# A fused attention and feed-forward layer: the first batch's score operands laid out by the tensor engine, and row maxima taken eleven slots ahead

### Which function is being tuned?

```python
# x: (8, 512, 256); 32 query heads and 8 key heads of 8 features each
q, k, v = x @ Wq.T, x @ Wk.T, x @ Wv.T            # split into heads
q = q * cos + rotate_half(q) * sin                # the same for k
k, v = repeat(k, 4), repeat(v, 4)                 # over heads
attn = softmax(q @ k.T * 8 ** -0.5)
x = layernorm(x + (attn @ v) @ Wo.T)
h = silu(x @ w_gate) * (x @ w_up)                 # (8, 512, 1024)
h = keep_the_two_largest_of_each_four(h)
x = layernorm(x + h @ w_down)
```

### Which lines change?

The first batch's stacks are no longer laid out by DMA. POOL builds ten-odd selection matrices (`perm`, in room that the split weights take later) from the identity; PE multiplies them with the rounded and the remaining features into a PSUM bank, so that one bank holds one place of a stack, and ACT (the first key stack: DVE) copies it into the stack. For the first two chunks of features ACT rounds straight from PSUM and DVE subtracts from PSUM; the third (the other half of the query heads) is transposed only in the first slot of maxima and split by POOL. Three of the ten stack places are made ahead of the maxima, seven between them. The 56 constant products that stood ahead of the first maxima (FILL_WAIT) are gone. LEAD is 11. The splits of the maxima stand one slot later, their transposes two (mt0: slot 30, half 1), and SP sends the query half, then the maxima, then the keys, and loads xT ahead of the first maxima of a step.

```diff
--- before.py
+++ after.py
@@ -50,7 +50,7 @@
 CHUNKS = 3
 SCALE = HD ** -0.5
 EPS = 1e-5
-LEAD = 12
+LEAD = 11
 
 HALF = S // 2
 
@@ -73,11 +73,11 @@
 
 
 MB_USES = [
-    ((2, 0), "qkv2", "A"), ((3, 0), "qkv3", "A"), ((3, 1), "oT1", "F"), ((4, 1), "mt1", "B"),
+    ((2, 0), "qkv2", "A"), ((3, 0), "qkv3", "A"), ((3, 1), "oT1", "F"), ((6, 1), "mt1", "B"),
     ((8, 1), "xT1", "F"), ((9, 1), "pT0", "A"), ((10, 1), "ott0", "B"), ((11, 1), "pT1", "A"),
-    ((12, 1), "mt2", "B"), ((13, 1), "pT2", "A"), ((18, 0), "qkv0", "Z"),
-    ((19, 0), "qkv1", "Z"), ((19, 1), "oT0", "B"), ((20, 1), "mt3", "B"), ((24, 1), "xT0", "B"),
-    ((26, 1), "ott2", "B"), ((28, 1), "mt0", "M"),
+    ((13, 1), "pT2", "A"), ((14, 1), "mt2", "B"), ((18, 0), "qkv0", "Z"),
+    ((19, 0), "qkv1", "Z"), ((19, 1), "oT0", "B"), ((22, 1), "mt3", "B"), ((24, 1), "xT0", "B"),
+    ((26, 1), "ott2", "B"), ((30, 1), "mt0", "M"),
 ]
 
 
@@ -85,7 +85,7 @@
 
 
 
-FILL_START, FILL_QKV, FILL_WAIT, FILL_MAX, FILL_KEY = 20, 16, 56, 5, 6
+FILL_START, FILL_QKV, FILL_MAX, FILL_KEY = 20, 24, 5, 6
 
 QKV_SLOTS = [slot for (slot, _), name, _ in MB_USES if name.startswith("qkv")]
 
@@ -105,7 +105,7 @@
     q, m = n // 32, n % 32
     half, heads = q // 2, q % 2
     e = m // 4 % 4 * 2 + m % 4 // 2
-    return 2 * (m // 16) + m % 2, 4 * heads + e % 4, 2 * half + e // 4
+    return 2 * (m // 16) + m % 2, 4 * heads + e // 2, 2 * half + e % 2
 
 
 def max_bank(b, n):
@@ -117,6 +117,13 @@
 
     eight = slot // 4 % 4
     return 2 * eight + i % 2, i // 2, slot % 4, slot // 16
+
+
+
+
+PERM_Q, PERM_K = (0, 4), (8, 10)
+FIRST_STACKS = (("q", 0, None), ("k", 0, None), ("q", 1, None), ("q", 2, 0), ("q", 3, 2),
+                ("q", 4, 8), ("k", 1, 9), ("q", 5, 12), ("q", 6, 14), ("q", 7, 16))
 
 
 class Batch:
@@ -150,7 +157,9 @@
 
     for at, name, stage in MB_USES:
         if step.first == -1 and stage == "Z":
-            at = (at[0] + 3, at[1])
+            at = (at[0] + 7, at[1])
+        if step.first == -1 and name == "pT2":
+            at = (SLOTS - LEAD, 1)
         if at == (slot, half):
             yield name, stage
     for at, name, stage in MA_USES:
@@ -320,6 +329,10 @@
 
             return (mb, ps_o, ps_s[:, 0, :], ps_s[:, 1, :])[tt] if b.r is None and b.first == 0 else mb
 
+        def features_bank(b, u):
+
+            return ps_o if b.first == 0 and u == K0 else mb
+
         early_in = sem("early_in")
         wqkv_in = sem("wqkv_in")
         wqkv_laid = sem("wqkv_laid")
@@ -348,6 +361,10 @@
         first_k_step = sem("first_k_step")
 
         stack_in = [[sem(f"stack_in{half}{pair}") for pair in range(2)] for half in range(2)]
+        perm_zeroed = sem("perm_zeroed")
+        perm_set, perm_done = sem("perm_set"), sem("perm_done")
+        stack_copied = sem("stack_copied")
+        first_k_copied = sem("first_k_copied")
         scored = sem("scored")
         maxed = sem("maxed")
         max_split = sem("max_split")
@@ -400,6 +417,13 @@
         hid_last = prob[:, 0:4, :].rearrange("p n t -> p (n t)").rearrange("p (f t) -> p f t", f=8)
         mag_last = prob[:, 4:8, :].rearrange("p n t -> p (n t)").rearrange("p (f t) -> p f t", f=8)
 
+
+        perm = wgu_sb[:, 1, 1].rearrange("p k f m -> p (k f) m")
+
+        def stack_bank(n):
+
+            return (ps_s[:, 0, :], ps_s[:, 1, :])[n % 2]
+
         def end_bank(n):
 
             return (ps_m[:, 0, :], ps_m[:, 1, :], ps_m[:, 2, :], ps_s[:, 1, :])[n % 4]
@@ -449,8 +473,11 @@
 
             w = KV * HD if u == K0 else P
             eng.wait_ge(mb_read, mb_count(b.plus(-LAG["A"]), f"pT{u}"))
-            for pair in range(2):
-                eng.wait_ge(stack_in[u // Q1][pair], b.count(STACK_IN[u // Q1], 0))
+            if b.first == 1:
+                eng.wait_ge(perm_done, len(FIRST_STACKS))
+            if b.first > 1:
+                for pair in range(2):
+                    eng.wait_ge(stack_in[u // Q1][pair], b.plus(-1).count(STACK_IN[u // Q1], 0))
             eng.sem_inc(passed, 1)
             ops.tensor_copy(feat_hi[0:w, u, :], feat_T[0:w, u, :]).then_inc(high_cast, 1)
             eng.wait_ge(high_cast, b.count(CHUNKS, u + 1))
@@ -535,31 +562,26 @@
                 bA, bM, bB, bF = (step.plus(LAG[s]) for s in "AMBF")
                 if bF.real:
                     move_x(Unit(bF, 1), False)
-                if bB.real:
-                    move_maxima(step, bB, 1)
                 if bA.plus(1).real:
                     sp.wait_ge(mb_filled, mb_count(step, "qkv3"))
                     sp.dma_start(xT_sb[:], xT[bA.plus(1).index]).then_inc(xT_in, 16)
-                if bA.real:
-                    sp.wait_ge(stack_set, 2)
+                if bB.real:
+                    move_maxima(step, bB, 1)
+                if bA.real and bA.first > 0:
+                    sp.wait_ge(stack_set, 1)
                     sp.wait_ge(pv_done, bA.plus(-2).count(32, 32))
-                    if bA.first == 0:
-
-                        send_k(sp, bA, 0)
-                        send_q(sp, bA, 0, 1)
-                        send_k(sp, bA, 1)
-                    else:
-                        for pair in range(2):
-                            send_q(sp, bA, 0, pair)
-                        for pair in range(2):
-                            send_k(sp, bA, pair)
+                    for pair in range(2):
+                        send_q(sp, bA, 0, pair)
                 if bB.real:
                     move_maxima(step, bB, 2)
+                if bA.real and bA.first > 0:
+                    for pair in range(2):
+                        send_k(sp, bA, pair)
                 if bF.real:
                     move_x(Unit(bF, 0), True)
                 if bB.real:
                     move_x(Unit(bB, 0), False)
-                if bA.real:
+                if bA.real and bA.first > 0:
                     for pair in range(2):
                         send_q(sp, bA, 1, pair)
                 if bB.real:
@@ -589,8 +611,15 @@
             def max_scores(b, n):
 
                 g, place, qt = max_tile(n)
-                if n in (0, 16, 32, 48):
-                    pe.wait_ge(stack_in[n // 32][n // 16 % 2], b.count(STACK_IN[n // 32], STACK_IN[n // 32]))
+                if b.first == 0:
+                    if n == 0:
+                        pe.wait_ge(first_k_copied, 1)
+                    if n in (0, 4, 8, 12):
+                        pe.wait_ge(stack_copied, n // 4 + 1)
+                    if n in (32, 36, 40, 44):
+                        pe.wait_ge(stack_copied, (n - 32) // 4 + 6)
+                elif n in (0, 16, 32, 48):
+                    pe.wait_ge(stack_in[n // 32][n // 16 % 2], b.plus(-1).count(STACK_IN[n // 32], STACK_IN[n // 32]))
                 if n % 2 == 0:
                     pe.wait_ge(maxed, b.count(TILES, n - 1))
                 rows = slice(ROWS * g, ROWS * g + SCORE_ROWS)
@@ -633,7 +662,7 @@
                 last_outputs = name in ("ott1", "ott3")
                 if last_outputs:
                     pe.wait_ge(ma_read, ma_free(Unit(b, name == "ott3"), "ott"))
-                elif not (name.startswith("qkv") and b.r is None and b.first == 0):
+                elif not ((name.startswith("qkv") or name == "pT1") and b.first == 0):
                     pe.wait_ge(mb_read, mb_count(step, name) - 1)
                 if name.startswith("ott"):
                     g = int(name[3:])
@@ -685,7 +714,7 @@
                     at = 2 * P if u == K0 else P * (u // Q1)
                     w = KV * HD if u == K0 else P
                     for tt in range(TT):
-                        mm = nc.tensor.transpose(mb[0:w, tt * P:(tt + 1) * P], qk[:, tt, at:at + w], id_f[:])
+                        mm = nc.tensor.transpose(features_bank(b, u)[0:w, tt * P:(tt + 1) * P], qk[:, tt, at:at + w], id_f[:])
                 else:
                     q = int(name[2:])
                     pe.wait_ge(max_split, b.count(4, q + 1))
@@ -733,6 +762,23 @@
                 if k == 15:
                     mm.then_inc(ma_filled, 1)
 
+            def first_stack(n):
+
+                what, place, _ = FIRST_STACKS[n]
+                u = K0 if what == "k" else (Q0, Q1)[place // 4]
+                w = KV * HD + 1 if what == "k" else P
+                high, rest = (PERM_K[i] + place if what == "k" else PERM_Q[i] + place % 4 for i in range(2))
+                pe.wait_ge(perm_set, 1)
+                pe.wait_ge(split_made, u + 1)
+                if n == 3:
+                    pe.wait_ge(first_k_copied, 1)
+                elif n > 1:
+
+                    pe.wait_ge(stack_copied, 1 if n == 2 else n - 2)
+                nc.tensor.matmul(stack_bank(n), perm[0:w, high, :], feat_hi[0:w, u, :], start=True, stop=False)
+                w = min(w, KV * HD) if what == "k" else P
+                nc.tensor.matmul(stack_bank(n), perm[0:w, rest, :], feat_lo[0:w, u, :], start=False, stop=True).then_inc(perm_done, 1)
+
             def burst(step, slot, half):
 
 
@@ -753,12 +799,14 @@
```

(76 more changed lines are left out.)

### Where does the old version spend its time?

The page is one execution under the profiler, slowest core; times in us unless marked ns, Lnnn a source line. Parts: engine busy times, 40 slices in busy tenths (PEclk is TensorE's granted clock), DMA queues, the critical chain, the costliest instruction groups (busy, mean ns, idle before and its releaser), DMA issues.

```text
span 1087.0 us, 19812 instructions
## 1 busy us (share of the span) xinstructions
PE 1035.9 (95%) x7252; PEld 578.1 (53%) x7252; DVE 908.5 (84%) x1831; ACT 710.1 (65%) x1031; POOL 496.2 (46%) x733
## 2 busy tenths in 40 slices
PE   7998999999999999999999999999999999999997
PEld 6754445454555545454555545455554545455467
DVE  3787779899898989889898989989898988989267
ACT  2046667676677767676777766777676767676652
POOL 5513101846157451865237451765239261523325
PEclk8999999999999999999999999999999999999999
DMA  5401400041001400032001500023000410000000
GB/s 202 53 2 39 67 2 12 21 73 24 21 6 37 75 2 22 21 56 41 3 20 31 79 8 23 22 36 60 1 22 2 78 18 22 2 2 21 2 21 21
DMA packets 22385, 34.54 MB, mean 32 GB/s; under 512 B 3600, under 2 KB 12944, under 8 KB 21904
## 3 DMA queue, kind: packets, MB, share of 16 engines
q1 hardware_dynamic: 21904, 32.75, 15.2%
q10 hardware_dynamic: 384, 0.52, 0.2%
HBM read 12.29 MB, written 4.19 MB: 15 GB/s over the span
## 4 chain that ended last, share of the span: by engine, by line
PE 73%; ACT 19%; issue 4%; DVE 1%; POOL 1%; DMA 1%; SPq 0%; ACTq 0%; POOLq 0%; DVEq 0%
PE ps_s L611 21%; ACT prob L883 17%; PE ps_o L627 10%; PE ma L731 9%; PE ma L719 6%; PE ma L720 5%; PE ma L721 4%; PE mb L673 3%; PE ma L705 3%; PE ma L583 2%; PE ps_m L597 2%; PE mb L688 1%; PE mb L694 1%; PE mb L650 1%; PE mb L643 1%
## 5 line engine op out<-in xcount | busy, mean ns | idle before, releaser
L1044 DVE TENSOR_REDUCE row_max<-ps_m 128x1 f32<-128x512 f32 x1024 | 661.3, 683 | 111.3 <-PE ps_m L597 109.0
L883 ACT ACTIVATE prob<-ps_s 128x1024 f32<-128x1024 f32 x512 | 525.0, 1025 | 272.4 <-PE ps_s L611 261.3
L611 PE MATMUL ps_s<-q_stack,k_stack 26*128 26x512 f32 x1024 | 265.7, 494 | 34.5 <-ACT prob L883 24.8
L627 PE MATMUL ps_o<-prob,v_aug 128*32 128x512 f32 x2048 | 272.8, 605 | 0.0
L611 PEld LDWEIGHTS ps_s<-q_stack,k_stack 26*128 26x128 f32 x1024 | 104.4, 181 | 314.6 <-ACT prob L883 249.6
L597 PE MATMUL ps_m<-k_stack,q_stack 24*128 24x512 f32 x1024 | 257.0, 494 | 0.3
L719 PE MATMUL ma<-feat_rest,wgu_sb 128*128 128x256 f32 x472 | 144.8, 307 | 0.0
L720 PE MATMUL ma<-feat_high,wgu_sb 128*128 128x256 f32 x472 | 132.4, 281 | 0.0
L721 PE MATMUL ma<-feat_high,wgu_sb 128*128 128x256 f32 x472 | 132.1, 280 | 0.0
L731 PE MATMUL ma<-wd_sb,hid 128*128 128x256 f32 x448 | 115.4, 395 | 0.0
L719 PEld LDWEIGHTS ma<-feat_rest,wgu_sb 128*128 128x128 f32 x472 | 88.6, 188 | 29.1 <-DVE hid L1088 16.4
(11 more groups left out here) (184 smaller groups left out, 1217.8 us busy)
## 6 DMA issues: line engine op xcount, KB each, us to landing
q_stack<-feat_hi SPq DMA_DIRECT2D x124, 64.0 KB
xT_sb<-in_xT SPq DMA_DIRECT2D x8, 512.0 KB, 3.6
xr<-in_x SPq DMA_DIRECT2D x16, 256.0 KB, 2.9
q_stack<-feat_lo SPq DMA_DIRECT2D x62, 64.0 KB
out<-xr SPq DMA_DIRECT2D x15, 256.0 KB, 2.2
k_stack<-feat_hi SPq DMA_DIRECT2D x64, 32.0 KB
prob<-in_wg SPq DMA_DIRECT2D x1, 1024.0 KB, 6.2
prob<-in_wu SPq DMA_DIRECT2D x1, 1024.0 KB, 8.2
```

Of the source, the lines that this page charges most:

```text
L611: mm = nc.tensor.matmul(ps_s[:, n % 2, :], k_stack[b.parity][rows, g // GROUPS, kt * P:(kt + 1) * P], q_stack[b.parity][rows, place:place ...
L627: mm = nc.tensor.matmul(ps_o[32 * at:32 * at + 32, :], v_aug[b.parity][:, kt, g, :], prob[:, (4 * quad + i) % 8, :], start=(quad % 8 == 0) ...
L883: nc.scalar.activation(prob[:, at:at + 2, :], ps_s[:, :, :], ACT.Exp, scale=SCALE).then_inc(exp_done, 1)
L1044: nc.vector.tensor_reduce(row_max[:, q % 2, qt % 2, g, place % 4:place % 4 + 1], ps_m[:, max_bank(b, n), :], AX.X, ALU.max).then_inc(maxed, 1)
```

### How fast was the old version?

| | |
|---|---|
| median of three runs | 1087.14 us |
| profiled execution | 1088.81 us, its span 1087.0 us |
| busy PE / DVE / ACT / POOL | 95% / 84% / 65% / 46% |
| row maxima on DVE (L1044) | x1024, mean 683 ns |
| exponentials on ACT (L883) | x512, mean 1025 ns, last begins at 1046.4 us |
| stretch 317 to 440 us (one step of 32 slots) | PE busy 119.44 of 123.00 us |
| stretch 1002.2 to 1054 us (no row maxima left) | PE busy 50.36, DVE 19.59, ACT 34.11 of 51.80 us |

### What was predicted before the run?

Steady slots were PE-busy (119.4 of 123 us per step), the start waited on DMA-laid stacks; -10.0 - 2.7 + 1.0 + 1.3 + 0.7 = -9.7 us, plus 0.5 for late maxima, gave 1078.0 us, range 1074.0 to 1083.0.

### Did it help?

New time over old: 1.0215, so slower.

The changed kernel took 1112.27 us (median; 1106.98 to 1116.01) against 1087.06 us: 1.0215 times as long, 95% interval 1.0196 to 1.0234. The forecast was 1078.0 us with a range of 1074.0 to 1083.0. The profiled execution took 1112.61 us, its span is 1110.8 us.

The account below looks back on a forecast made before the run.

Parts of the forecast that it names:

- the steady slots: Steps after the start: later transposes change no work; 0.5 us in all added for waits on maxima arriving late.
- The way that the prediction named for the other side: In the steps: maxima arriving late at all 31 later turns, 0.45 us each, add 14 us, giving 1091 us in all.
- The path to the first maximum: At the start, rotated keys to first maximum with PE-made stacks: 16.4 + 4.3 = 20.7 us, 10.0 us earlier than 30.73.
- 683 ns of DVE for each of 44 maxima: First maxima at the start: DVE reductions priced at 683 ns; one slot fewer takes four off, 2.7 us.
- 10.0 + 2.7 - 1.0 - 1.3: Start: earlier first maximum 10.0, four fewer reductions 2.7, against seven stack places 1.0 and PE's wait at first keys 1.3 us.
- The weights' split: At the start, on POOL: the first exponential waits for it; it should end just before that; no cost given.
- The 1.3 us of waiting: Ahead of the first keys: first quarter's maxima, transposed some 3 us before, arrive late, so PE waits some 1.3 us.

### Why was the prediction wrong?

The forecast was 1078.0 us (1074.0 to 1083.0), the changed kernel took 1112.3, and the kernel before 1087.1.

**The steps were forecast almost unchanged, and they decided the result.** The prediction put 0.5 us in all on the steady slots, for late maxima: it said that the later transposes change no work there, and gave the shift of the maxima tiles by one slot no term at all. The work is the same, but the time went from 124.4 to 127.5 us per step, 25.5 us over eight steps (a part of the first one's 4.1 us is the clock's, see below). The main cause is which of TensorE's row groups meet in a burst. With maxima twelve slots ahead, the two query-major and the two key-major tiles read four different groups of 32 partitions, and in most bursts they start within 0.01 us of one another. With eleven, every fourth slot has both kinds on the same two groups, and there the query-major pair starts 0.34 to 0.35 us behind the other, in the bursts of 62 slots and in no others. Altering only the order of the maxima tiles in the changed kernel, so that the groups differ in every slot, took it from 1112.3 to 1087.2 us; sharing groups in 61 slots of the kernel before took that from 1087.8 to 1115.6 us; and LEAD alone put back to 12 in the changed kernel gave 1089.0 us.

The Trainium skill, "TensorE: Matmul & The Clock Gate", Part 3 (The mechanism), says that a weight load overlaps with matmuls in flight only when its row group differs. The same page's table in "Why this matters for your kernels" has matmuls with few rows run concurrently when each reads a row group of its own. The trace agrees on the matmuls, with 0.01 us between them where the groups differ and 0.35 us between the pairs where they are shared. It differs on the loads: in a shared slot the second pair's loads start 0.11 us behind the first pair's matmuls (455.05 against 454.94), which by the profile run until 455.44 on the same groups, and only the second pair's matmuls come later (455.29).

**The way that the prediction named for the other side was neither the cause nor of the size.** It said that the maxima might arrive late at 31 turns, 14 us in all, and the time come to 1091 us. They do arrive late, at 19 turns, and PE's weight loads wait 21.3 us for them in all. But the changed kernel with only the order of the maxima tiles altered has the same 21.3 us of waits and steps of 124.0 us, shorter than the 124.4 of before. Such a wait is counted from the weight load before it, and PE's matmuls fill most of it: PE is idle for 0.21 to 0.25 us at each, 4.6 us in all. The length of the step is what shows a cost.

**The path to the first maximum came out by luck.** 20.7 us was forecast and 21.27 measured, 9.5 us earlier than before. But the forecast was 4.3 us behind keys rotated at 16.4, and it was 6.4 us behind keys rotated at 14.85. PE transposes the queries first and so waits for their rotation too (to 15.40 us), it makes a place of the query stack ahead of the key stack's, and its products ran at half clock from 17.9 us on. In the kernel with only the order of the maxima tiles altered, where the clock fell at 20.3 us, the same path took 5.3 us.

**What followed it was mis-sized by the clock, for which the sum had no term.** The prediction took 683 ns of DVE for each of 44 maxima, as before, where TensorE's clock was full from the first maximum to the first exponential. In the changed kernel the clock was granted at half from 17.9 to 41.8 us and from 58.9 to 69.1 us. At half clock a half-slot of maxima took 2.09 us instead of 1.27 or 1.28, PE set its length and not DVE (busy for 19.87 and 11.60 of 20.50 us), and the first exponential came only 1.75 us earlier instead of the 10.4 us that the terms of the sum up to there give (10.0 + 2.7 - 1.0 - 1.3). With only the order of the maxima tiles altered, the first exponential came 2.8 us earlier and step 0 then took 3.2 us longer than before, with the clock at half until 75.0 us: the start's gain was given back entirely. With that order and five constant products in each half-slot of the first maxima, one execution in ten took 1078.5 us, at a mean clock of 0.999, and the median was 1087.8; that one suggests what the change could give if the clock held, but it has no trace. That it is so near the forecast is chance: it is another kernel.

**The weights' split ended in time, but something else waited for it.** The prediction had it end just before the first exponential, which waits for it. It waited 16.1 us on POOL for the last stack and ended at 57.0 us, 5.7 us ahead of the first exponential. But the split of the first quarter's maxima stood behind it: their last reduction had ended at 51.7 us, POOL took them up at 56.97, and PE idled 1.64 us at their transpose, right ahead of the second stretch at half clock. The 1.3 us of waiting that the prediction put ahead of the first keys was not there: PE went on to them at 61.38 us without a gap. What the wait on POOL cost was not tried by itself.

**What stays open** is why the clock falls and stays at half in this stage. It is not idleness alone: putting back the block of 56 products in the changed kernel left it falling at 32.5 us, with PE busy for 93% of the time before, and staying at half for 51 us with PE busy nearly all of it. Five products in every half-slot removed the second stretch in the profiled execution, but not the first, and the median did not move. The four executions of the changed kernel, 1106.98 to 1116.01 us, have mean clocks of 0.992 to 0.977; even the fastest is 20 us slower than the kernel before, and with only the order of the maxima tiles altered the kernel took 1087.2 us at a mean clock of 0.983. So the clock is not what made the change a loss.

### What carries over to other kernels?

When two streams of matmuls with few rows run interleaved, a shift of one against the other is also a shift of which row groups meet: write down the groups of both for every slot before shifting, and reorder one stream if they collide. A wait on a weight load is not yet a cost; look at the idle time of the matmuls and compare the length of the stage. A gain in a stage that PE bounds holds only if the granted clock does, so ask for each term at which of the two levels its row was read.

### What did the runs show of the hardware beyond what was expected?

- Two pairs of matmuls of 24 to 26 rows and 512 columns on shared row groups: 0.34 to 0.35 us between their starts at full clock, and 0.44 to 0.45 us per slot of two bursts in the end (3.5 us per step of eight such slots between the changed kernel and the one with only the order of the maxima tiles altered, 3.6 between the kernel before and the same with shared groups). The program writes the two kinds in turn; on shared groups the trace shows both key-major tiles first and both query-major ones behind them.
- The granted clock fell to half with PE busy (9.76 of 10.50 us) and stayed there for 51 us of nearly gapless work; in the starts of the other kernels with stacks made by PE it stayed for 10 to 34 us at a time. Executions of one kernel differed by 14 us (1078.5 to 1092.7), with mean granted clocks of 0.999 to 0.986; that the clock is the cause is argued from these means, not traced.
